# Two-band attention and a spectral filter on eight cores: transposes and output products cut into row tiles of 64 partitions, and a new order of residuals, late weights and end

## The chip, the cores and the metric

The kernel runs on the 8 cores of one Trainium2 chip. Image b of four is on the cores 2b and 2b + 1, each of which produces one half of its columns; no core writes to another. The metric is the device time of the slowest core in microseconds (us). Engines are named as in the profile: PE is TensorE (matmuls and transposes), PEld its weight loads, DVE is VectorE, ACT is ScalarE, POOL is GpSimd, SP is the engine that issues the DMAs.

## The reference, cut to what matters

```python
for _ in range(2):                        # Haar wavelet, two levels
    w = dwt2(cur); hps.append(w[..., 32:]); cur = w[..., :32]
cur = cur + 0.25 * axial_mhsa(cur, lp)    # low band, 32 x 32
for l in (1, 0):                          # coarse level 32 x 32, fine level 64 x 64
    mixed = einsum('gd,bhwdc->bhwgc', mix_ws[l], hps[l].reshape(B, H, W, 3, 32))
    att = axial_mhsa(mixed, hp)           # three high bands as a batch
    cur = idwt2(concat([cur, hps[l] + gain[l] * att]))

def axial_mhsa(x, p):                     # 4 heads of 32
    for axis in (columns, rows):
        X = layernorm(x); Q, K, V = X @ wq + bq, X @ wk + bk, X @ wv + bv
        A = softmax(Q @ K.T * 32 ** -0.5) # along the axis
        x = (A @ V) @ wp + bp
    return x

trend = moving_average(cur, 25)           # along one image axis
out = trend + irfft(modes_mixed(rfft(cur - trend)[:64], w_real + 1j * w_imag))
```

## The kernel before

Everything is float32. The attention is cut into 48 units, each of four lines (fine columns, coarse columns, coarse rows) or eight half lines (rows). `SEGMENTS` (line 63) gives their order: 16 fine column units, 8 coarse column units, 8 fine column units, 4 coarse row units, 12 fine row units. A unit is fine where a line has 64 positions, coarse where it has 32. Two column units, or one row unit, share a pair of token tiles.

A loop over `n` runs 48 steps on every engine in the same order, and each engine works on several units at once. On PE a step n is `unit_step` (line 1316):

- `scores(n)` (L1249): 32 products of 32 x 64 tiles into the four banks of `ps_score`. It waits until DVE has read the scores of unit n - 1 (`s_sub`) and until ACT has copied the transposed weights of unit n - 2 out of `ps_score` (`s_ptc`).
- `queries(n + 1)` (L1220), and where a pair begins `transposed_tokens` (L1204).
- `outputs(n - 3, 0)` (L1311): heads 0 and 1 of the attended values `u_t` of unit n - 3 times the output weights `w_out`, 128 x 132 each.
- `transposed_weights(n - 1)` (L1265): the softmax weights `prob` of unit n - 1 are transposed in blocks of 128 x 128 into the banks 0 and 1 of `ps_score`, eight for a fine unit and four for a coarse one. It waits for the exponentials of unit n - 1 and until DVE has read the banks 0 and 1 of unit n (`s_sub`).
- `outputs(n - 3, 1)`: heads 2 and 3.
- `attended(n - 2)` (L1293): weights times values, tiles of 64 x 32 or 32 x 32.

A product of float32 operands is two MATMUL instructions with a weight load each in the trace, a transpose is one. So a fine step has 64 MATMULs for the scores, 8 for the queries, 2 for tokens, 4 + 4 for the outputs, 8 transposes, and 16 or 32 for the attended values.

ACT copies out of PSUM: the queries (`q_t`), the tokens (`z_t`), the transposed weights (`prob_t`, L951, for a fine unit in two halves, one after each four transposes, `copy_transposed`), the attended values (`u_t`), and runs the exponentials (L1052). DVE takes the maximum and subtracts it (L769 and L771, twice a fine unit), and divides the outputs by the softmax sum (`scale_heads(n - 3)`, L794 and L799). POOL adds the four heads (L655, L662). SP stores the result to DRAM and loads the row tiles from it.

`w_out` is diagonal in blocks of 32 rows by 33 columns, so of 128 x 132 elements a quarter is not zero. It holds centered weights for the column units; the row units need the uncentered ones, and `late_weights` (L1019) copies them in: for the high bands four copies by ACT in step 35 (`LATE_WEIGHT_STEPS`, line 150), behind the exponentials of that step. The output product of unit 33 in step 36 waits for them (`s_wlate`).

At the end (PE from line 1348, DVE from line 916) four more things are interleaved with the last units: the products of the spectral part (`mode_dft_product` L1181 and `spectral_product` L1192, eight MATMULs each for four channels), the trend that DVE adds to them (`add_trend`, L752), the fine residuals (`add_attention`, L861: attention that came back from DRAM, times a gain, plus the band), and the last synthesis (`last_columns`, L869) with the final products (L1377). On DVE the order is

```python
dve.wait_ge(s_fload[0], 16 * 4)
add_attention(0).then_inc(s_fres, 1)
scale_heads(STEPS - 3)
dve.wait_ge(s_fload[1], 16 * 4)
dve.wait_ge(s_highmove, 32)
add_attention(1).then_inc(s_fres, 1)
scale_heads(STEPS - 2)
scale_heads(STEPS - 1)
```

where `s_fload[1]` counts the loads of the second band's attention.

Of the kernel before, what the change touches and what calls it, by code (L numbers as in the profile page):

```python
# [16 lines left out]
ALU = mybir.AluOpType  # L17
# [6 lines left out]
PART = 128  # L24
# [15 lines left out]
AUG = CH + 1  # L40
HEAD_OUT = UNITS * AUG
GROUPS = CH // 4
# [107 lines left out]
LATE_WEIGHT_STEPS = {21: (LOW, (0, 1)), 22: (LOW, (2, 3)), 35: (HIGH, (0, 1, 2, 3))}  # L150
# [34 lines left out]
def half_image(nc, t):  # L185
# [3 lines left out]
    with ctx:  # L189
# [75 lines left out]
        head_pairs = sb("head_pairs", [PART, 256])  # L265
        by_head = sb("by_head", [PART, 2, 512])
# [313 lines left out]
        def _(pool):  # L580
# [66 lines left out]
            def sum_of_heads(u):  # L647
# [5 lines left out]
                span = 2 * PART  # L653
                heads = by_head[:, u % 2, 0:2 * span]
                nc.gpsimd.tensor_tensor(head_pairs[:, 0:span], heads[:, 0:span], heads[:, span:2 * span], ALU.add).then_inc(s_pairsum, 1)  # L655
# [3 lines left out]
                to = lines(out_ring[:, p % 2, 0:PART])  # L659
                if not seg.rows:  # L660
                    to = out_ring[:, p % 2].rearrange("p (cp g c) -> p cp g c", cp=2, c=CH)[:, u - first_unit(p)]
                nc.gpsimd.tensor_tensor(to, lines(head_pairs[:, 0:PART]), lines(head_pairs[:, PART:span]), ALU.add).then_inc(s_outc, 1)  # L662
# [22 lines left out]
        def _(dve):  # L685
# [69 lines left out]
            def scores_less_max(u):  # L755
# [5 lines left out]
                if u >= 2:  # L761
                    dve.wait_ge(s_pt, 2 * (u - 1))
# [92 lines left out]

            def add_attention(band, chans=slice(0, CH)):
# [15 lines left out]
            def unit_step(n):  # L872
                if segment_of(n):
                    scores_less_max(n)
# [51 lines left out]
            heads = by_head[:, (STEPS - 1) % 2, 0:4 * PART]  # L926
            dve.wait_ge(s_scaled, STEPS)
            dve.wait_ge(s_outc, STEPS - 1)
            nc.vector.tensor_tensor(head_pairs[:, 0:2 * PART], heads[:, 0:2 * PART], heads[:, 2 * PART:], ALU.add).then_inc(s_pairsum, 1)
            dve.wait_ge(s_pairsum, STEPS)  # L930
            dve.wait_ge(s_store[(PAIRS - 1) % 2], stored(PAIRS - 3))
            nc.vector.tensor_tensor(out_ring[:, (PAIRS - 1) % 2, 0:PART], head_pairs[:, 0:PART], head_pairs[:, PART:2 * PART], ALU.add).then_inc(s_outc, 1)


            for g in range(HEAD_GROUPS, GROUPS - 2):
                add_trend(g)
# [215 lines left out]
        def _(pe):  # L1152
# [70 lines left out]
            def scores(u):  # L1223
# [9 lines left out]
                if u >= 2:  # L1233
                    pe.wait_ge(s_ptc, 2 * (u - 1))
# [186 lines left out]
```

## Time and profile before

| | us |
|---|---|
| median of 3 runs | 290.4 (289.56 to 290.54) |
| the profiled execution | 289.49 |
| its span on the slowest core (core 4) | 287.7 (all cores 285.0 to 287.7) |
| PE busy / DVE / ACT / POOL | 256.6 / 223.6 / 191.0 / 139.0 |

The span runs from the first to the last instruction of the slowest core; the 1.8 us between it and the execution's own time lie around it. Busy times are the sums of an engine's instructions, and matmuls overlap, so they say where work is dense and not what ends the time. In the timeline a row merges neighbouring instructions of one kind: start, time from the first's start to the last's end, engine, line, operation, destination and sources, tile, count, and in brackets what the engine waited for. In the chain of waits a piece is the time from its start to the next piece.

### The profile page before, as it was taken

Reading aid. Unit: us, or ns where it says so; the run is one execution under the profiler, and the core shown is the slowest. Engines: PE = TensorE matmul, PEld = TensorE weight load, DVE = VectorE, ACT = ScalarE, POOL = GpSimd, SP = SyncE. Lnnn points to the kernel's source line nnn. Section 1 sums busy time; section 2 is a strip of 40 time slices with the busy share of each in tenths; the row PEclk is TensorE's granted clock in tenths of the full one; section 3 lists DMA queues with packets and bytes.
Section 4 is the critical chain, followed back from the end, with each engine's and each line's share of the span. In section 5 each row is a group of like instructions: output and inputs, shape, how many; then the busy total and the mean of one; then the engine's idle time right before and its main releaser. Section 6 shows DMA issues by size and latency. Waiting matters only on the chain.

```text
span 287.7 us, 13668 instructions; the slowest of 8 cores (285.0 to 287.7 us)
## 1 busy us (share of the span) xinstructions
PE 256.6 (89%) x5736; PEld 222.9 (77%) x5736; DVE 223.6 (78%) x424; ACT 191.0 (66%) x398; POOL 139.0 (48%) x226
## 2 busy tenths in 40 slices
PE   0794799999899999899999999999889999984994
PEld 0684777878688887788888888898778888873993
DVE  1899899999889979676779787566578999973464
ACT  2854577788977787467667778766677878772031
POOL 4473445666534654366336545664456656341100
PEclk9999599999999999999999999999999999999699
DMA  6970000641101010111012212222112312132204
GB/s 133 230 132 2 5 2 2 116 70 16 21 11 22 15 23 9 23 16 19 12 27 49 47 33 45 48 41 60 30 33 73 53 33 38 32 67 39 37 11 146
DMA packets 36968, 13.09 MB, mean 46 GB/s; under 512 B 32075, under 2 KB 34635, under 8 KB 36908
## 3 DMA queue, kind: packets, MB, share of 16 engines
q1 hardware_dynamic: 36908, 12.22, 21.9%
q8 instruction: 46, 0.75, 1.2%
q14 instruction: 14, 0.11, 0.2%
HBM read 6.71 MB, written 4.19 MB: 38 GB/s over the span
## 4 chain that ended last, share of the span: by engine, by line
PE 75%; DVE 10%; issue 5%; ACT 3%; DMA 3%; POOL 1%; SPq 1%; DVEq 0%; POOLq 0%
PE ps_pair L1220 17%; PE ps_out L1311 15%; PE ps_score L1265 14%; PE ps_score L1249 13%; PE ps_pair L1293 11%; PE ps_pair L1204 3%; DMA x_rows<-in_x 2%; PE ps_pair L1192 2%; DVE mixed_fine L698 2%; DVE high L690 1%; PE ps_score L1181 1%; DMA x_rows<-fine_out 1%; DVE high L720 1%; DVE row_sums L869 1%; ACT prob L1052 1%
## 5 line engine op out<-in xcount | busy, mean ns | idle before, releaser
L1311 PE MATMUL ps_out<-w_out,u_t 128*128 128x132 f32 x384 | 59.9, 281 | 4.7 <-DVE by_head L799 4.0
L951 ACT ACTIVATE prob_t<-ps_score 128x512 f32<-128x512 f32 x84 | 46.3, 595 | 23.8 <-PE ps_score L1265 23.7
L769 DVE TENSOR_REDUCE row_max<-ps_score 128x8 f32<-128x512 f32 x72 | 49.3, 685 | 15.6 <-PE ps_score L1249 15.0
L1220 PE MATMUL ps_pair<-z_t,w_score 128*128 128x128 f32 x384 | 54.8, 286 | 2.3 <-issue 1.4
L1311 PEld LDWEIGHTS ps_out<-w_out,u_t 128*128 128x128 f32 x384 | 51.2, 193 | 5.4 <-issue 5.3
L1249 PEld LDWEIGHTS ps_score<-z_t,q_t 32*64 32x64 f32 x3072 | 38.3, 132 | 21.0 <-issue 20.6
L1220 PEld LDWEIGHTS ps_pair<-z_t,w_score 128*128 128x128 f32 x384 | 46.8, 192 | 6.5 <-issue 2.1
L771 DVE TENSOR_TENSOR prob<-ps_score,row_max 128x512 f32<-128x512 f32 x72 | 49.8, 691 | 2.5
L1249 PE MATMUL ps_score<-z_t,q_t 32*64 32x64 f32 (+1 forms) x3072 | 44.8, 230 | 6.4 <-issue 2.3
L1265 PE MATMUL ps_score<-wide_in,prob 128*128 128x128 f32 x336 | 46.1, 278 | 4.1 <-DVE prob L771 1.5
L1052 ACT ACTIVATE prob<-prob 128x1024 f32<-128x1024 f32 (+1 forms) x48 | 45.0, 938 | 0.9 <-DVE prob L771 0.8
L951 ACT ACTIVATE u_t<-ps_pair 128x512 f32<-128x512 f32 x48 | 28.7, 597 | 23.3 <-PE ps_pair L1293 23.2
L1265 PEld LDWEIGHTS ps_score<-wide_in,prob 128*128 128x128 f32 x336 | 37.7, 143 | 7.6 <-issue 5.4
L655 POOL TENSOR_TENSOR head_pairs<-by_head 128x256 f32<-128x256 f32 x47 | 35.1, 747 | 14.0 <-DVE by_head L799 14.0
L951 ACT ACTIVATE q_t<-ps_pair 128x512 f32<-128x512 f32 x48 | 28.6, 596 | 14.7 <-PE ps_pair L1220 14.4
L1293 PE MATMUL ps_pair<-prob_t,values 64*32 64x256 f32 (+3 forms) x1280 | 36.9, 296 | 0.5 <-ACT z_t L1037 0.5
L645 POOL TENSOR_TENSOR z<-x_centered,x_rstd 128x256 f32<-128x256 f32 x16 | 10.0, 628 | 52.1 <-ACT x_rstd L1084 52.1
L799 DVE TENSOR_TENSOR by_head<-ps_out,recip 128x512 f32<-128x512 f32 x48 | 33.2, 691 | 1.7
L614 POOL TENSOR_TENSOR values<-z,ones_column 128x256 f32<-128x256 f32 x32 | 19.8, 620 | 20.2 <-PE ps_pair L1293 20.0
L1293 PEld LDWEIGHTS ps_pair<-prob_t,values 64*32 64x32 f32 (+1 forms) x1280 | 19.4, 105 | 6.6 <-issue 0.8
L662 POOL TENSOR_TENSOR out_ring<-head_pairs 128x128 f32<-128x128 f32 x47 | 21.4, 455 | 5.6
L794 DVE RECIPROCAL recip<-ps_out 128x16 f32<-128x16 f32 x48 | 12.1, 253 | 14.2 <-PE ps_out L1311 14.0
(106 smaller groups left out, 288.0 us busy)
## 6 DMA issues: line engine op xcount, KB each, us to landing
x_rows<-in_x SPq DMA_DIRECT2D x8, 256.0 KB, 6.8
fine<-out_ring SPq DMA_DIRECT2D x48, 32.0 KB, 2.0
x_in<-fine SPq DMA_DIRECT2D x24, 64.0 KB, 2.6
out<-row_diffs SPq DMA_DIRECT2D x4, 256.0 KB, 2.6
fine_out<-out_ring SPq DMA_DIRECT2D x48, 16.0 KB, 1.5
x_rows<-fine_out SPq DMA_DIRECT2D x12, 64.0 KB, 3.0
coarse_rows<-low SPq DMA_DIRECT2D x4, 128.0 KB
x_rows<-high SPq DMA_DIRECT2D x2, 256.0 KB, 4.3
```

The source lines that it names most:

```text
L655: nc.gpsimd.tensor_tensor(head_pairs[:, 0:span], heads[:, 0:span], heads[:, span:2 * span], ALU.add).then_inc(s_pairsum, 1)
L662: nc.gpsimd.tensor_tensor(to, lines(head_pairs[:, 0:PART]), lines(head_pairs[:, PART:span]), ALU.add).then_inc(s_outc, 1)
L769: nc.vector.tensor_reduce(most[:, slots], src[:, slots], AX.X, ALU.max).then_inc(s_max, 1)
L771: nc.vector.tensor_tensor(dst[:, slots], src[:, slots], wide[:, slots], ALU.subtract).then_inc(s_sub, 1)
L799: nc.vector.tensor_tensor(by_head_bank, outs[:, :, :, 0:CH], by_bank.unsqueeze(3).to_broadcast([PART, 2, 2 * UNITS, CH]), ALU.mult).then_i ...
L951: copy = lambda out, src, scale=1.0: nc.scalar.activation(out, src, ACT.Copy, scale=scale)
L1052: nc.scalar.activation(part, part, ACT.Exp).then_inc(s_exp, 1)
L1220: last = mm(out, w_score[:, g.weights, head], tokens, start=True, stop=True)
L1249: last = mm(ps_score[rows, s, to:to + g.length], q_t[chans, u % 2, asking], z_t[chans, p % 2, keys], start=True, stop=True)
L1265: last = nc.tensor.transpose(ps_score[:, half, PART * k:PART * (k + 1)], prob[:, u % 2, col:col + PART], identity)
L1293: last = mm(to, values[keys, p % VALUES, CHUNK * cp + s], prob_t[keys, u % 2, asked], start=True, stop=True)
L1311: last = mm(ps_out[:, head // 2, HEAD_OUT * (head % 2):HEAD_OUT * (head % 2 + 1)], u_t[:, u % 2, PART * head:PART * (head + 1)], w_out[:, ...
```

## The change

The change does these things:

- A transpose of 128 x 128 becomes two of 64 partitions each: partitions 0 to 63 of `prob` go to bank 0 of `ps_score`, partitions 64 to 127 to bank 1, each 128 x 64. A fine unit has 16 of them instead of 8, a coarse one 8 instead of 4. Only the last counts `s_pt` up, and ACT copies the whole unit in one instruction, which puts the halves in place.
- An output product of 128 x 132 (one head) becomes two of 64 partitions and 66 columns, one in each bank of `ps_out`; the blocks left out are zeros. The order of the results in `ps_out` changes, and the sums over heads on POOL and DVE follow it.
- On PE all outputs of unit n - 3 come ahead of the transposes of unit n - 1.
- The four copies of the late high weights go from ACT to DVE, to the beginning of step 35.
- At the end, DVE scales the heads of unit 45 ahead of the first residual and takes the second residual out of the units into the trend sums; PE computes the outputs of unit 46 ahead of the attended values of unit 47; ACT copies one spectral product later.

```diff
-                heads = by_head[:, u % 2, 0:2 * span]
-                nc.gpsimd.tensor_tensor(head_pairs[:, 0:span], heads[:, 0:span], heads[:, span:2 * span], ALU.add).then_inc(s_pairsum, 1)
+                heads = by_head[:, u % 2].rearrange("p (b h f) -> p b h f", b=2, h=2)
+                pairs = head_pairs.rearrange("p (b f) -> p b f", b=2)
+                nc.gpsimd.tensor_tensor(pairs, heads[:, :, 0], heads[:, :, 1], ALU.add).then_inc(s_pairsum, 1)
...
-                    dve.wait_ge(s_pt, 2 * (u - 1))
+                    dve.wait_ge(s_pt, u - 1)
...
+            def late_high_weights():
+
+                dve.wait_ge(s_out, SEGMENTS[3].end)
+                for part in range(UNITS):
+                    rows, cols = slice(CH * part, CH * (part + 1)), slice(AUG * part, AUG * part + CH)
+                    nc.vector.tensor_copy(w_out[rows, HIGH, :, cols], heads_of(high_weights[rows])).then_inc(s_wlate, 1)
...
             def unit_step(n):
+                if n == HIGH_WEIGHT_STEP:
+                    late_high_weights()
                 if segment_of(n):
                     scores_less_max(n)
...
+            scale_heads(STEPS - 3)
             dve.wait_ge(s_fload[0], 16 * 4)
             add_attention(0).then_inc(s_fres, 1)
-            scale_heads(STEPS - 3)
-            dve.wait_ge(s_fload[1], 16 * 4)
-            dve.wait_ge(s_highmove, 32)
-            add_attention(1).then_inc(s_fres, 1)
             scale_heads(STEPS - 2)
             scale_heads(STEPS - 1)
...
             for g in range(HEAD_GROUPS, GROUPS - 2):
+                if g == HEAD_GROUPS + 2:
+                    dve.wait_ge(s_fload[1], 16 * 4)
+                    dve.wait_ge(s_highmove, 32)
+                    add_attention(1).then_inc(s_fres, 1)
                 add_trend(g)
...
-                banks = 2 if segment_of(u).fine else 1
-                for bank in range(banks):
-                    act.wait_ge(s_pt, 2 * u + bank + 3 - banks)
-                    copy(prob_t[:, u % 2, BLOCK * bank:BLOCK * (bank + 1)], ps_score[:, bank]).then_inc(s_ptc, 3 - banks)
+                act.wait_ge(s_pt, u + 1)
+                size = segment_of(u).columns
+                copy(prob_t[:, u % 2, 0:size].rearrange("p (k upper q) -> p upper k q", upper=2, q=HALF),
+                     ps_score[:, 0:2, 0:size // 2].rearrange("p upper (k q) -> p upper k q", q=HALF)).then_inc(s_ptc, 1)
...
-                for half in range(2 if g.fine else 1):
-                    for k in range(4):
-                        col = BLOCK * half + PART * k
-                        last = nc.tensor.transpose(ps_score[:, half, PART * k:PART * (k + 1)], prob[:, u % 2, col:col + PART], identity)
-                    last.then_inc(s_pt, 1 if g.fine else 2)
+
+                for k in range(g.columns // PART):
+                    for upper in range(2):
+                        rows = slice(HALF * upper, HALF * (upper + 1))
+                        last = nc.tensor.transpose(ps_score[:, upper, HALF * k:HALF * (k + 1)], prob[rows, u % 2, PART * k:PART * (k + 1)],
+                                                   identity[rows, rows])
+                last.then_inc(s_pt, 1)
...
-                for head in range(2 * bank, 2 * bank + 2):
-                    last = mm(ps_out[:, head // 2, HEAD_OUT * (head % 2):HEAD_OUT * (head % 2 + 1)], u_t[:, u % 2, PART * head:PART * (head + 1)],
-                              w_out[:, g.weights, head], start=True, stop=True)
-                if bank:
-                    last.then_inc(s_out, 1)
+                for head in range(HEADS):
+                    for k in range(2):
+                        rows = slice(HALF * k, HALF * (k + 1))
+                        last = mm(ps_out[:, k, PAIR_OUT * head:PAIR_OUT * (head + 1)], u_t[rows, u % 2, PART * head:PART * (head + 1)],
+                                  w_out[rows, g.weights, head, PAIR_OUT * k:PAIR_OUT * (k + 1)], start=True, stop=True)
+                last.then_inc(s_out, 1)
...
                 if segment_of(n - 3):
-                    outputs(n - 3, 0)
+                    outputs(n - 3)
                 if segment_of(n - 1):
                     transposed_weights(n - 1)
-                if segment_of(n - 3):
-                    outputs(n - 3, 1)
                 if segment_of(n - 2):
                     attended(n - 2)
...
             transposed_weights(STEPS - 1)
-            outputs(STEPS - 3, 0)
-            outputs(STEPS - 3, 1)
+            outputs(STEPS - 3)
             attended(STEPS - 2)
             mode_dft_product(HEAD_GROUPS + 1)
+            outputs(STEPS - 2)
             attended(STEPS - 1)
-            for u in (STEPS - 2, STEPS - 1):
-                outputs(u, 0)
-                outputs(u, 1)
+            outputs(STEPS - 1)
```

PE in one step of the fine row units, before (names and tiles are those of the program: output, operands, output tile, count of products):

```order
L1249 MATMUL ps_score<-z_t,q_t 64x64 x32
L1220 MATMUL ps_pair<-z_t,w_score 128x128 x4
L1204 MATMUL ps_pair<-wide_in,z 128x128 x2
L1311 MATMUL ps_out<-w_out,u_t 128x132 x2
L1265 MATMUL ps_score<-wide_in,prob 128x128 x8
L1311 MATMUL ps_out<-w_out,u_t 128x132 x2
L1293 MATMUL ps_pair<-prob_t,values 32x4x32 x16
```

and the same step in the changed kernel, whose lines are numbered some 14 to 18 higher:

```order
L1263 MATMUL ps_score<-z_t,q_t 64x64 x32
L1234 MATMUL ps_pair<-z_t,w_score 128x128 x4
L1218 MATMUL ps_pair<-wide_in,z 128x128 x2
L1329 MATMUL ps_out<-w_out,u_t 128x66 x8
L1280 MATMUL ps_score<-wide_in,prob 128x64 x16
L1309 MATMUL ps_pair<-prob_t,values 32x4x32 x16
```

The outputs stand in one group ahead of the transposes, and between the transposes and the next scores only the attended values are left.

DVE at the end, from the last subtraction of a maximum on, before:

```order
L771 TENSOR_TENSOR prob<-ps_score,row_max 128x512
L794 RECIPROCAL recip<-ps_out 128x16
L799 TENSOR_TENSOR by_head<-ps_out,recip 128x512
L861 SCALAR_TENSOR_TENSOR x_rows<-x_rows,high 64x1024
L794 RECIPROCAL recip<-ps_out 128x16
L799 TENSOR_TENSOR by_head<-ps_out,recip 128x512
L861 SCALAR_TENSOR_TENSOR x_rows<-x_rows 64x1024
L794 RECIPROCAL recip<-ps_out 128x16
L799 TENSOR_TENSOR by_head<-ps_out,recip 128x512
L794 RECIPROCAL recip<-ps_out 128x16
L799 TENSOR_TENSOR by_head<-ps_out,recip 128x512
L929 TENSOR_TENSOR head_pairs<-by_head 128x256
```

and in the changed kernel, from the first scaling of heads behind that subtraction on:

```order
L802 TENSOR_TENSOR by_head<-ps_out,recip 128x512
L871 SCALAR_TENSOR_TENSOR x_rows<-x_rows,high 64x1024
L797 RECIPROCAL recip<-ps_out 128x16
L802 TENSOR_TENSOR by_head<-ps_out,recip 128x512
L797 RECIPROCAL recip<-ps_out 128x16
L802 TENSOR_TENSOR by_head<-ps_out,recip 128x512
L939 TENSOR_TENSOR head_pairs<-by_head 128x256
L943 TENSOR_TENSOR out_ring<-head_pairs 128x128
L755 TENSOR_TENSOR spectral<-ps_pair,matrices 128x512 x2
L871 SCALAR_TENSOR_TENSOR x_rows<-x_rows 64x1024
L755 TENSOR_TENSOR spectral<-ps_pair,matrices 128x512 x2
```

The second residual (the second row of 64x1024, L861 before and L871 now) stood ahead of the scaling of units 46 and 47; now it follows them and two trend sums.

PE at the end, from the outputs of unit 45 on, in the changed kernel:

```order
L1329 MATMUL ps_out<-w_out,u_t 128x66 x8
L1309 MATMUL ps_pair<-prob_t,values 32x4x32 x16
L1195 MATMUL ps_score<-matrices,mode_w 128x128 x4
L1329 MATMUL ps_out<-w_out,u_t 128x66 x8
L1309 MATMUL ps_pair<-prob_t,values 32x4x32 x16
L1329 MATMUL ps_out<-w_out,u_t 128x66 x8
L1206 MATMUL ps_pair<-matrices,mode_dft 128x128 x4
```

Before, both of the last two groups of outputs stood behind the last attended values; now the outputs of unit 46 stand ahead of them.

## Rows read from the trace of the kernel before

**Rows 1.** The page: its first line, and the first of part 4, the chain.

```profile
span 287.7 us, 13668 instructions; the slowest of 8 cores (285.0 to 287.7 us)
...
PE 75%; DVE 10%; issue 5%; ACT 3%; DMA 3%; POOL 1%; SPq 1%; DVEq 0%; POOLq 0%
```

**Rows 2.** Timeline of one fine column step without tokens: PE, and ACT's copy.

```profile
163.43 0.91 PE L1249 MATMUL ps_score<-z_t,q_t 32*64 32x64 f32 x64
164.35 1.13 PE L1220 MATMUL ps_pair<-z_t,w_score 128*128 128x128 f32 x8
165.32 0.62 PE L1311 MATMUL ps_out<-w_out,u_t 128*128 128x132 f32 x4
165.90 1.06 PE L1265 MATMUL ps_score<-wide_in,prob 128*128 128x128 f32 x8
...
166.63 1.08 ACT L951 ACTIVATE prob_t<-ps_score 128x512 f32<-128x512 f32 x2 [0.51 <-PE ps_score L1265]
...
166.80 0.62 PE L1311 MATMUL ps_out<-w_out,u_t 128*128 128x132 f32 x4
167.35 0.66 PE L1293 MATMUL ps_pair<-prob_t,values 64*32 64x256 f32 x16
167.94 0.31 PE L1249 MATMUL ps_score<-z_t,q_t 32*64 32x64 f32 x8
```

**Rows 3.** Timeline: where steps 39 and 46 begin, seven steps with tokens apart.

```profile
213.66 0.31 PE L1249 MATMUL ps_score<-z_t,q_t 32*64 32x64 f32 x8
...
246.51 0.31 PE L1249 MATMUL ps_score<-z_t,q_t 32*64 32x64 f32 x8
```

**Rows 4.** Groups by line and shape: busy us, mean ns | idle before, releasers.

```profile
L1265 PE MATMUL ps_score<-wide_in,prob 128*128 128x128 f32 x336 | 46.1, 278 | 4.1 <-DVE prob L771 1.5 <-issue 1.4 <-ACT prob L1052 1.0
...
L1311 PEld LDWEIGHTS ps_out<-w_out,u_t 128*128 128x128 f32 x384 | 51.2, 193 | 5.4 <-issue 5.3
...
L1265 PEld LDWEIGHTS ps_score<-wide_in,prob 128*128 128x128 f32 x336 | 37.7, 143 | 7.6 <-issue 5.4 <-ACT prob L1052 1.2
...
L1052 ACT ACTIVATE prob<-prob 128x1024 f32<-128x1024 f32 x36 | 37.6, 1045 | 0.8 <-DVE prob L771 0.8
```

**Rows 5.** Timeline of step 11, whose scores waited for ACT's copy.

```profile
77.78 1.07 ACT L951 ACTIVATE prob_t<-ps_score 128x512 f32<-128x512 f32 x2
...
79.00 0.90 PE L1249 MATMUL ps_score<-z_t,q_t 32*64 32x64 f32 x64 [0.20 <-ACT prob_t L951]
...
79.83 0.38 PE L1220 MATMUL ps_pair<-z_t,w_score 128*128 128x128 f32 x1
```

**Rows 6.** Chain of waits: one group of spectral products, at the end.

```profile
272.53 0.89 PE ps_score L1181 x8
```

**Rows 7.** Timeline: the outputs of unit 33 in step 36.

```profile
198.94 0.69 PE L1311 MATMUL ps_out<-w_out,u_t 128*128 128x132 f32 x4 [0.68 <-ACT w_out L951]
```

**Rows 8.** Timeline of the end: PE, DVE and SP.

```profile
260.78 1.17 PE L1311 MATMUL ps_out<-w_out,u_t 128*128 128x132 f32 x8
...
263.62 1.22 DVE L861 SCALAR_TENSOR_TENSOR x_rows<-x_rows 64x1024 f32<-64x1024 f32 x1 [4.03 <-DMA x_rows<-fine_out]
...
266.00 2.10 PE L1311 MATMUL ps_out<-w_out,u_t 128*128 128x132 f32 x8 [4.05 <-DVE by_head L799]
...
267.89 1.92 PE L1192 MATMUL ps_pair<-matrices,mode_dft 128*128 128x128 f32 x8
...
269.93 1.74 SPq L516 DMA_DIRECT2D fine_out<-out_ring  x4
...
271.71 1.37 SPq L538 DMA_DIRECT2D x_rows<-fine_out  x2
...
276.87 0.42 DVE L861 SCALAR_TENSOR_TENSOR x_rows<-x_rows 64x256 f32<-64x256 f32 x1
```

**Rows 9.** Stretch: us, five engines' busy (x), granted PE clock, DMA share, GB/s.

```profile
266.00:271.00 5.00, 5.00 (x23) 5.00 (x24) 2.30 (x5) 0.00 (x0) 1.11 (x2) 0.50 0.19 30
```

**Rows 10.** Chain of waits, step 37: a gap that no wait explains.

```profile
202.35 1.40 issue
```

More of the change, by code:

```diff
@@ L41 @@
 HEAD_OUT = UNITS * AUG
+PAIR_OUT = HEAD_OUT // 2
 GROUPS = CH // 4
@@ L148 @@
 COARSE_WEIGHT_STEPS = {5: 0, 6: 1, 7: 2, 8: 3}
[L150 removed]
+LATE_WEIGHT_STEPS = {21: (LOW, (0, 1)), 22: (LOW, (2, 3))}
+HIGH_WEIGHT_STEP = 35
 HEAD_GROUPS = len(SPECTRAL_STEPS)
@@ L658, in sum_of_heads @@
                 pool.wait_ge(s_pairsum, u + 1)
[L659 to L662, printed above, removed]
+                first = 0 if seg.rows else PART * (u - first_unit(p))
+                to = out_ring[:, p % 2, first:first + PART].rearrange("p (b f) -> p b f", b=2)
+                nc.gpsimd.tensor_tensor(to, pairs[:, :, 0:HALF], pairs[:, :, HALF:PART], ALU.add).then_inc(s_outc, 1)
             def unit_step(n):
@@ L914, in _ @@
                 unit_step(n)
+            scale_heads(STEPS - 3)
             dve.wait_ge(s_fload[0], 16 * 4)
             add_attention(0).then_inc(s_fres, 1)
[L918 to L921 removed]
             scale_heads(STEPS - 2)
             scale_heads(STEPS - 1)
[L926 removed]
+            heads = by_head[:, (STEPS - 1) % 2].rearrange("p (b h f) -> p b h f", b=2, h=2)
+            pairs = head_pairs.rearrange("p (b f) -> p b f", b=2)
             dve.wait_ge(s_scaled, STEPS)
             dve.wait_ge(s_outc, STEPS - 1)
[L929 removed]
+            nc.vector.tensor_tensor(pairs, heads[:, :, 0], heads[:, :, 1], ALU.add).then_inc(s_pairsum, 1)
             dve.wait_ge(s_pairsum, STEPS)
             dve.wait_ge(s_store[(PAIRS - 1) % 2], stored(PAIRS - 3))
[L932 removed]
+            to = out_ring[:, (PAIRS - 1) % 2, 0:PART].rearrange("p (b f) -> p b f", b=2)
+            nc.vector.tensor_tensor(to, pairs[:, :, 0:HALF], pairs[:, :, HALF:PART], ALU.add).then_inc(s_outc, 1)
             for g in range(HEAD_GROUPS, GROUPS - 2):
+                if g == HEAD_GROUPS + 2:
+                    dve.wait_ge(s_fload[1], 16 * 4)
+                    dve.wait_ge(s_highmove, 32)
+                    add_attention(1).then_inc(s_fres, 1)
                 add_trend(g)
@@ L1021, in late_weights @@
                 rows, cols = slice(CH * part, CH * (part + 1)), slice(AUG * part, AUG * part + CH)
-                act.wait_ge(s_out, SEGMENTS[1 if st == LOW else 3].end)
-                src = high_weights[rows] if st == HIGH else low_weights[rows, PART:2 * PART]
-                copy(w_out[rows, st, :, cols], by_head(src)).then_inc(s_wlate, 1)
+                act.wait_ge(s_out, SEGMENTS[1].end)
+                copy(w_out[rows, st, :, cols], by_head(low_weights[rows, PART:2 * PART])).then_inc(s_wlate, 1)
             def copy_mode_dft(g):
@@ L1294, in attended, with outputs @@
                 last.then_inc(s_u, 1)
-            def outputs(u, bank):
+            def outputs(u):
                 g = segment_of(u)
```

9 lines of the change are left out of this document (4 added, 5 removed).

## The prediction

> **What bounds the kernel now.** I read the page's first line and its chain of waits first: PE holds 75% of the chain and "issue" 5% [rows 1]. The median of 290.4 is 0.9 us above the profiled execution's 289.49, against which I work; 0.3% is also 0.9 us, about what a measurement of this kernel can tell from no change. Then I went through PE's timeline step by step. A fine column step without tokens runs from scores to scores without a gap, 167.94 - 163.43 = 4.51 us [rows 2]; seven row steps with tokens take (246.51 - 213.66) / 7 = 4.69 us each [rows 3]. So the middle is bound by PE's own order of work, with ACT's copy of the transposed weights only just beside it: the copy ends at 166.63 + 1.08 = 167.71, the next scores start at 167.94 [rows 2]. Of the 36 fine units, 16 steps with tokens and 8 without go at that pace; three stand at the ends, and nine already wait for DVE or ACT. The 12 coarse units are shorter. The last stretch is another regime: PE waits 4.05 us there, and then runs at a granted clock of 0.50, the lower level of 1.2 GHz [rows 8, 9].
>
> **The fine step after the change.** The outputs now stand ahead of the transposes. Between the last transpose and the next scores only the attended values are left, which took 167.94 - 167.35 = 0.59 us [rows 2], while a copy takes 1.07 [rows 2, 5]. Today the copy's first half runs behind four transposes, and the outputs of heads 2 and 3 cover the second. So the copy comes onto the path: the scores of the next step will wait for ACT, as they did in step 11 [rows 5]. I add up the new cycle.
>
> - Scores held by the copy, to the queries: 79.83 - 79.00 = 0.83 [rows 5].
> - Queries: 165.32 - 164.35 = 0.97 [rows 2].
> - The turn from 128 x 128 to row tiles, which the trace does not show. Lower bound 0.09, from outputs to attended values: an overlap of 165.48 - 165.32 = 0.16 between two full groups falls to 167.42 - 167.35 = 0.07 [rows 2]. Upper bound 0.24, from scores to queries: no overlap at 164.34, and the eight queries need 0.97 where eight products of that size need 0.89 [rows 2, 6]. I take 0.18, nearer the upper, as the products behind it load 128 columns like the queries.
> - Outputs: 16 MATMULs on two tiles, 8 rounds. A round has half the columns of w_out, but still loads 128 columns of `u_t`; loads of products take 193 ns on average, of transposes 143 [rows 4]. I charge a round like a full product, 8 in 0.89 [rows 6], so 0.87. If columns alone count, 0.45; if two tiles' loads go one after another, 1.8.
> - Transposes: 16 with half the columns on two tiles. Before, eight took 166.80 - 165.90 = 0.90 [rows 2]. Side by side they take half, 0.46. For it speaks that 64 score products on tiles of 32 x 64 need only 0.91, 14 ns each against 112 for a transpose, where half as many columns alone would make 56 [rows 2]. Upper bound 0.93.
> - The last transpose ends some 0.16 after the next group could start, ACT begins 0.10 later, the copy of 1024 columns takes 1.04 (exponentials of that width 1.045 [rows 4], two halves 1.07 [rows 5]), and 79.00 - 78.85 = 0.15 go by until the scores [rows 5].
>
> Sum: 0.83 + 0.97 + 0.18 + 0.87 + 0.46 + 0.16 + 0.10 + 1.04 + 0.15 = 4.76 us, 0.25 longer than 4.51. With tokens (two more products of 0.11) it is 4.98, 0.29 longer than 4.69. PE's own work does fall, from 0.58 + 0.55 + 0.90 = 2.03 for outputs and transposes [rows 2] to 1.33; what the uncovered copy costs is more than these 0.70. 8 x 0.25 + 16 x 0.29 = **+6.6 us**. The nine waiting steps I cost at nothing: what they wait for is longer than the 0.29; if that cover were gone, 9 x 0.29 = 2.6 more.
>
> The Trainium skill ("TensorEngine Tiling (Array Packing)", Key Properties) says that a change of tiling mode drains TensorE, which speaks against this change, since it adds a turn to every step. The overlap that falls to 0 between scores and queries agrees [rows 2]. By that rule the sum below holds; without it rival 1 would.
>
> **Coarse steps.** Their transposes wait for DVE's subtraction: all transposes together idle 4.1 us, 1.5 of it put down to DVE [rows 4]. With the outputs ahead that wait is covered, and the copy of 512 columns hides behind attended values of about 1.0. **-1.5**, bounds 0 and -4.1.
>
> **Late weights.** The outputs of unit 33 waited 0.68 us for ACT [rows 7]. On DVE the copies come at the start of step 35, ahead of DVE's own wait for the scores. **-0.7**; if DVE is late by them, 0.
>
> **The end.** DVE waited 4.03 us for the second residual's load, took 1.22 for it, and only then scaled unit 46; so PE's last outputs waited until 266.00 [rows 8]. That load is the last thing in the chain that a reorder can pass by. After the change the outputs of unit 46 are ahead of the last attended values: they ended at 260.78 + 1.17 = 261.95, now 0.59 earlier, at 261.4. Scaling takes 266.00 - 264.84 = 1.16 from DVE's free moment to PE's start, so unit 47 starts at 262.5: -3.5. The clock's fall came behind the wait; without it I take the upper level (2.4 GHz). Then the outputs need 0.87 + 0.18 instead of 267.89 - 266.00 = 1.89, and the next spectral products 0.89 [rows 6] instead of 1.71, 1.71 and 1.02: -0.84 - 1.77. Together **-6.1**; if the clock stays down, -3.5. The second residual (1.22) now falls into DVE's free time of about 1.1 between trend sums, ahead of the work on the image at 276.87 [rows 8]. Next late could be the load of the last pair: its store was issued at 269.93, its last load's issue ended at 273.08, and DVE took it by 276.87 [rows 8], so 3.2 to 6.9 us after the store. The new store stands at 262.5 + 1.05 + 1.16 + 0.5 = 265.2, its data at 268.4 to 272.1; DVE wants it at 270.8. So 0 to 1.3 of the gain may be lost; I take 0.
>
> **Instructions.** PE gets 720 more MATMULs (8 for each of 48 units' outputs, 8 for each of 36 fine and 4 for each of 12 coarse transposes) and as many loads. Gaps that no wait explains ("issue") hold 5% of the chain [rows 1], some 14.4 us, one of them 1.40 long in step 37, among small MATMULs [rows 10]. Most are the short steps from engine to engine, which the change leaves alone; of the long ones I let an eighth more instructions make +0.5. Bounds: 0, and +3.6 if all of it grows by a quarter, twice the share of the instructions.
>
> **Sum:** 6.6 - 1.5 - 0.7 - 6.1 + 0.5 = -1.2 us: 288.3 for the profiled execution, **289.2** against the median. With the bounds of turns (24 x (0.06 to -0.09)), coarse steps and gaps this case lies within about 286 and 292.5, and both signs are in it.
>
> **Rivals.**
>
> 1. *No price for the turn from queries to outputs.* If row tiles start as a full group does, 0.18 x 24 = 4.3 us go: 284.9. For it: two full groups overlap by 0.16. Against it: both turns that the trace shows lose overlap [rows 2].
> 2. *The outputs halve too.* If loads of 128 columns hide, the group takes 0.45: another 0.42 x 24 = 10, to 279. For it: loads overlap PE's work. Against it: loads of products take longer than those of transposes [rows 4], which a hidden load need not. The Trainium skill (the same page, Theoretical Speedup) puts two row tiles at up to twice the speed, which would be this case.
> 3. *Row tiles one after another (slower).* If both tiles of a transpose, in their own banks, do not run at once, the group stays at 0.87 to 0.9, the copy starts 0.43 later, and each of 24 steps grows by that: +10.3, to 299.5. It decides from 0.46 + 1.2 / 24 = 0.51 us of the group on. Against it speak the score products [rows 2].
> 4. *Instruction supply.* If finer instructions take the gaps to the upper bound, +3.6 instead of +0.5: 292.3, slower. For it: the 1.40 us lie in a step of the middle, with nothing late by the trace [rows 10]; against it, one gap is no pattern. It decides from 1.7 us of added gaps on.
> 5. The change does not do what it says: in the listed order the groups stand as told, so only the copy in one piece could differ; I give it nothing of its own.
>
> **How the numbers follow.** My sum 0.47, rival 1 0.13, rival 2 0.07, rival 3 0.13, rival 4 0.20. Left out of the range are rivals 2 and 3, together 0.20: from 283.0 (rival 1 with the better bounds) to 295.0 (rival 4 with the worse). The sum's own range alone is 286 to 292.5. Faster by over 0.3% (under 289.5): 0.56 of the sum's case, rivals 1 and 2, a tenth of rival 4, 0.48. Within: 0.29 of the sum's case and a fifth of rival 4, 0.17. Slower: the rest, with rival 3, 0.35.
>
> **What the changed profile would show.** Right: in steady steps the scores' idle time is put down to ACT's `prob_t`, a step takes 4.76 and 4.98, the outputs' 16 MATMULs 0.87, the transposes' 0.46; the outputs in step 36 start without a wait; the last outputs wait under 1 us, and the granted clock stays near 1.00 where it was 0.50 [rows 9]. Wrong: outputs of 0.45, transposes of 0.9, scores that wait for nothing, "issue" in the chain well over its 5%, or a wait for `fine_out` that moves to the work on the image.

## The result, and the profile after

The changed kernel takes 300.28 us (299.06 to 301.48, four runs) against 289.98 of the kernel before on the same chip: 1.036 times, 95% interval 1.030 to 1.043. It is slower where 1.2 us less was forecast, and outside the range. Some executions of each kernel take some per cent longer, with a lower granted clock on one die or both; times here and below are medians of the others. The profiled execution took 299.28 us, with a span of 297.5 on core 6 (rows 1 show 287.7). The page of the changed kernel, its first line and the first two of part 4, the chain:

```profile
span 297.5 us, 15024 instructions; the slowest of 8 cores (291.8 to 297.5 us)
...
PE 68%; ACT 13%; issue 6%; DVE 5%; DMA 3%; SPq 2%; POOL 1%; ACTq 0%; POOLq 0%
PE ps_pair L1234 17%; PE ps_out L1329 16%; PE ps_score L1263 15%; ACT prob_t L966 11%; PE ps_score L1280 8%; PE ps_pair L1309 4%; PE ps_pair L1218 2%; DMA narrow_in<-in_narrow 2%; PE ps_score L1195 2%; SPq L520 2%; PE ps_out L1206 1%; DVE row_sums L879 1%; PE ps_pair L1174 1%; DMA x_rows<-fine_out 1%; DVE prob L774 1%
```

ACT's copy, which was not among the chain's lines of 1% and more, now holds 11% of it. The timeline shows why, PE and ACT in a fine column step without tokens of the changed kernel (answers to rows 2):

```profile
159.63 0.90 PE L1263 MATMUL ps_score<-z_t,q_t 32*64 32x64 f32 x64 [0.67 <-ACT prob_t L966]
160.46 1.16 PE L1234 MATMUL ps_pair<-z_t,w_score 128*128 128x128 f32 x8
161.55 1.11 PE L1329 MATMUL ps_out<-w_out,u_t 64*128 64x66 f32 x16
162.49 0.67 PE L1280 MATMUL ps_score<-wide_in,prob 64*128 64x64 f32 x16
163.09 0.66 PE L1309 MATMUL ps_pair<-prob_t,values 64*32 64x256 f32 x16
163.26 1.02 ACT L966 ACTIVATE prob_t<-ps_score 128x1024 f32<-128x1024 f32 x1 [1.00 <-PE ps_score L1280]
164.43 0.39 PE L1263 MATMUL ps_score<-z_t,q_t 32*64 32x64 f32 x18 [0.68 <-ACT prob_t L966]
```

The step takes 164.43 - 159.63 = 4.80 us, before 4.51; the scores wait 0.67 for the copy. That is the forecast almost to the number. It is worth some 6 us, though, and the kernel lost 10 with an end that is shorter. So I cut all cores' PE timelines at the first scores of steps 0, 17, 25, 33, 39 and 47. In us, mean of the eight cores (e1 to e12 are the experiments below, where padding is explained):

| | to step 0 | 0-16 fine | 17-24 coarse columns | 25-32 fine | 33-38 rows | 39-46 fine rows | end |
|---|---|---|---|---|---|---|---|
| before | 23.9 | 82.1 | 37.6 | 37.4 | 31.8 | 37.4 | 36.6 |
| changed | 23.7 | 84.2 | 41.5 | 39.7 | 30.9 | 41.3 | 33.2 |
| before, new end (e3) | 23.9 | 82.0 | 37.4 | 37.4 | 32.2 | 37.4 | 31.9 |
| before, 152 padded (e9) | 24.0 | 82.4 | 37.0 | 37.6 | 29.3 | 37.4 | 34.7 |
| before, 208 padded (e10) | 23.7 | 81.4 | 37.0 | 37.5 | 30.6 | 46.1 | 35.7 |
| changed, 80 padded (e12) | 23.8 | 86.0 | 35.4 | 40.1 | 31.6 | 41.8 | 32.3 |

Fine steps add 2.1 and 2.3 where 2.4 and 2.0 were forecast. Not forecast: coarse column steps, in which the outputs' new order should have saved, add 3.9, and the last fine steps 3.9 in place of 2.3. PE's timeline of coarse step 20 in the changed kernel:

```profile
122.02 0.84 PE L1263 MATMUL ps_score<-z_t,q_t 32*64 32x32 f32 x62
123.62 0.30 PE L1263 MATMUL ps_score<-z_t,q_t 32*64 32x32 f32 x2 [0.75 <-issue]
123.84 1.16 PE L1234 MATMUL ps_pair<-z_t,w_score 128*128 128x128 f32 x8
...
127.44 0.28 PE L1263 MATMUL ps_score<-z_t,q_t 32*64 32x32 f32 x8
```

The scores halt after 62 of 64 MATMULs for 0.97 us, with no wait named (the row's 0.75 counts from the modelled end; a gap here is the time from the start of one PE instruction to the start of the next). I numbered PE's instructions (MATMULs, weight loads and waits) in order of their start. Between 100 and 255 us the eight cores of the changed kernel have 39 gaps of over 0.95 us, and **all 39 stand ahead of an instruction whose number leaves 187 divided by 256**. In the kernel before there are 25: 17 at such places, and one on each core in step 47, at another number. The sum of gaps over 0.1 us at these places, from 100 to 262 us, is 3.6 us per core before (2.1 to 4.4) and 9.6 after (7.3 to 11.2). The page's part 3 (queue, packets, MB, share of 16 engines) has a row whose packets fit that spacing, first before, then changed:

```profile
q8 instruction: 46, 0.75, 1.2%
```

```profile
q8 instruction: 51, 0.84, 1.2%
```

11864 PE instructions before make 46 packets, 13256 now 51: one packet of 16 KB for about 256 instructions. On core 6 the last packet ahead of the gap above ran from 121.38 to 122.31; PE's last instruction started at 122.65, the next at 123.62, 1.31 us behind the packet's end. This holds everywhere: in all fourteen traces, from 100 to 262 us, the 351 gaps of over 0.95 us at these places end 1.0 to 1.6 us behind the end of such a packet, and of the 2619 places with a gap under 0.1 none stands nearer than 1.06 behind one. By these times PE waits there for the next block of its instructions. In the changed kernel the packet ahead of such a gap started 1.7 to 3.5 us after PE had passed the place before.

The Trainium skill ("Advanced Engine Details and Errata", ISA Cache) gives cache lines of 16 KB, 256 instructions. The spacing and the size of the packets here agree. The Trainium skill ("Runtime: NRT & Kernel Launch", Instruction fetch mechanics) calls the cost of crossing such a block mostly hidden. Here the gaps come to 3.6 us per core before and 9.6 after, and the measurement decides.

A gap can cost more than itself: on core 6 the granted clock fell to 0.50, the lower level, behind one of 1.69 us that ended at 215.80. Stretches of the changed kernel (columns as in rows 9):

```profile
214.00:219.00 5.00, 3.52 (x84) 2.99 (x78) 2.52 (x4) 2.48 (x6) 2.71 (x5) 0.79 0.21 46
219.00:224.00 5.00, 4.77 (x125) 4.11 (x124) 1.96 (x5) 2.97 (x5) 1.48 (x3) 0.50 0.02 4
224.00:229.00 5.00, 4.63 (x73) 3.96 (x72) 3.42 (x7) 1.74 (x3) 1.60 (x4) 0.69 0.25 65
```

Between the two levels that is some 10 us at 0.50. Between 40 us and step 47 the clock fell on five of the changed kernel's cores (for 3 to 10 us) and on two of the kernel before, each time behind a gap of 1.48 us or more; but two gaps of 1.75 were followed by no fall. The five cores reached step 47 after 262.4 us on average, the other three after 259.5, though these three had the longer gaps in sum.

### The profile page after: what moved, and what is told of

It is laid out like the page before. It is cut to its first block, busy times and chain, and to the rows that moved or that the text cites. A ratio compares the mean times of both kernels' runs of the same rounds, so it can differ in the third digit from the quotient of the medians.

```text
span 297.5 us, 15024 instructions; the slowest of 8 cores (291.8 to 297.5 us)
## 1 busy us (share of the span) xinstructions
PE 248.0 (83%) x6456; PEld 213.2 (72%) x6456; DVE 223.3 (75%) x428; ACT 185.0 (62%) x358; POOL 138.8 (47%) x226
## 4 chain that ended last, share of the span: by engine, by line
PE 68%; ACT 13%; issue 6%; DVE 5%; DMA 3%; SPq 2%; POOL 1%; ACTq 0%; POOLq 0%
PE ps_pair L1234 17%; PE ps_out L1329 16%; PE ps_score L1263 15%; ACT prob_t L966 11%; PE ps_score L1280 8%; PE ps_pair L1309 4%; PE ps_pair L1218 2%; DMA narrow_in<-in_narrow 2%; PE ps_score L1195 2%; SPq L520 2%; PE ps_out L1206 1%; DVE row_sums L879 1%; PE ps_pair L1174 1%; DMA x_rows<-fine_out 1%; DVE prob L774 1%
## 5 line engine op out<-in xcount | busy, mean ns | idle before, releaser
L966 ACT ACTIVATE prob_t<-ps_score 128x1024 f32<-128x1024 f32 (+1 forms) x48 | 44.0, 917 | 47.5 <-PE ps_score L1280 47.4
L1263 PEld LDWEIGHTS ps_score<-z_t,q_t 32*64 32x64 f32 x3072 | 40.0, 134 | 45.9 <-issue 45.6
L1263 PE MATMUL ps_score<-z_t,q_t 32*64 32x64 f32 (+1 forms) x3072 | 46.3, 233 | 29.0 <-ACT prob_t L966 20.4
L1234 PE MATMUL ps_pair<-z_t,w_score 128*128 128x128 f32 x384 | 57.5, 295 | 1.6 <-issue 1.0
L1329 PE MATMUL ps_out<-w_out,u_t 64*128 64x66 f32 x768 | 55.1, 283 | 0.9 <-ACT u_t L966 0.8
L1329 PEld LDWEIGHTS ps_out<-w_out,u_t 64*128 64x128 f32 x768 | 48.3, 192 | 8.4 <-issue 5.4
L1234 PEld LDWEIGHTS ps_pair<-z_t,w_score 128*128 128x128 f32 x384 | 48.4, 197 | 4.9 <-issue 1.9
L966 ACT ACTIVATE q_t<-ps_pair 128x512 f32<-128x512 f32 x48 | 28.6, 596 | 31.0 <-PE ps_pair L1234 30.9
L802 DVE TENSOR_TENSOR by_head<-ps_out,recip 128x512 f32<-128x512 f32 x48 | 33.2, 692 | 1.7
L1280 PE MATMUL ps_score<-wide_in,prob 64*128 64x64 f32 x672 | 30.6, 229 | 2.6 <-DVE prob L774 1.8
L1280 PEld LDWEIGHTS ps_score<-wide_in,prob 64*128 64x128 f32 x672 | 28.7, 152 | 3.3 <-issue 3.1
L632 POOL TENSOR_TENSOR x_centered<-mixed_fine,x_shift 128x256 f32<-128x256 f32 x12 | 9.7, 809 | 21.0 <-issue 15.7
```

Of the source, the lines that this page charges most:

```text
L802: nc.vector.tensor_tensor(by_head_bank, outs[:, :, :, 0:CH], by_bank.unsqueeze(3).to_broadcast([PART, 2, 2 * UNITS, CH]), ALU.mult).then_i ...
L966: copy = lambda out, src, scale=1.0: nc.scalar.activation(out, src, ACT.Copy, scale=scale)
L1234: last = mm(out, w_score[:, g.weights, head], tokens, start=True, stop=True)
L1263: last = mm(ps_score[rows, s, to:to + g.length], q_t[chans, u % 2, asking], z_t[chans, p % 2, keys], start=True, stop=True)
L1280: last = nc.tensor.transpose(ps_score[:, upper, HALF * k:HALF * (k + 1)], prob[rows, u % 2, PART * k:PART * (k + 1)], identity[rows, rows])
L1329: last = mm(ps_out[:, k, PAIR_OUT * head:PAIR_OUT * (head + 1)], u_t[rows, u % 2, PART * head:PART * (head + 1)], w_out[rows, g.weights, h ...
```

## The experiments

**Moving the places alone.** Small transposes of 32 x 32 (two PE instructions each) go into a part of PSUM that is overwritten later; all other work stays. In the first two runs they stand ahead of step 0:

```diff
             weight_products(LOW)
+            for _ in range(40):   # e4: 104
+                nc.tensor.transpose(ps_u[0:CH, 0:CH], identity[0:CH, 0:CH], identity[0:CH, 0:CH])
```

The changed kernel with 80 instructions more: 

> The changed kernel with 40 small transposes (32 x 32, 80 instructions of PE with their loads) in PE's idle time at the start; nothing else moves. Theory A, instruction supply: every gap of PE above 0.95 us between 100 and 260 us in the changed kernel lies at an instruction whose number is 187 modulo 256, and such places stand in the dense scores of the coarse column steps 20 to 24. 80 instructions more ahead of them move these places into the attended values or transposes, where PE is slower than the supply: the gaps at these places fall from about 10 us to 3 to 5 per core, and the time from 300.3 to 293 to 296. Rival B, the gaps belong to the place in the program (a late q_t, a wait that the profile does not name): gaps stay in the scores of steps 20 to 24, time 299 to 301.

Measured (e1): 295.0 us, 1.014 times the kernel before (1.006 to 1.021); gaps 5.9 us per core, steps 17 to 24 35.5 us, in a profiled execution of 298.9. Theory A by place and time, though more of the gaps is left than its 3 to 5.

The kernel before with 208 more: 

> The kernel before with 104 small transposes (208 instructions of PE) in the idle time at the start, nothing else. Theory A, instruction supply: the places at every 256 instructions move into the dense scores of more steps, gaps there rise from 2.3 to 4.6 us per core to 8 to 11, and the time from 290.0 to 294 to 297, with no change of the work. Rival B: gaps belong to the place in the program: 290 within 1 us.

Measured (e4): 301.1 us, 1.033 (1.028 to 1.039), gaps 10.7 us. That is more than theory A's 294 to 297, but the first scores also came 4.3 us later. So the padding went into steps 0 and 1, where PE waits:

```diff
+                if n in (0, 1):
+                    for _ in range(38):   # e10: 52, e12: 20
+                        nc.tensor.transpose(ps_out[0:CH, 1, 0:CH], identity[0:CH, 0:CH], identity[0:CH, 0:CH])
                 if segment_of(n - 1):
                     transposed_weights(n - 1)
```

> The kernel before with 76 small transposes (152 instructions of PE) in steps 0 and 1, where PE waits anyway, so that the first scores are not later; the work of the 48 units is as before. Theory A, the places at every 256 instructions: gaps there fall from 3.6 us per core to under 1.5, most of it in steps 17 to 24 and 33 to 38; the time falls from 290.5 by 2.5 to 4, to 286.5 to 288. Rival B, no effect of place: 290 to 291.5.

> As the run before this, with 104 small transposes (208 instructions) in steps 0 and 1. Theory A: the places fall into the scores of steps 38 to 46, gaps of 9 to 12 us per core, steps 39 to 46 take 44 to 47 us in place of 37.4, the time 296 to 299, with the first scores where they were. Rival B: 290 to 291.5.

Measured: with 152 instructions (e9) 285.5 us, 0.982 (0.972 to 0.992), gaps 1.0 us; with 208 (e10) 299.2 us, 1.026 (1.014 to 1.038), gaps 9.9 us, steps 39 to 46 46.1 us, the first scores where they were. Theory A in both, with times 1.0 below and 0.2 above its ranges. Fifty-six PE instructions that do nothing make more than 10 us. The second run's PE in steps 38 and 39 (core 1, its slowest):

```profile
204.78 0.68 PE L1249 MATMUL ps_score<-z_t,q_t 32*64 32x64 f32 x39
206.75 0.35 PE L1249 MATMUL ps_score<-z_t,q_t 32*64 32x64 f32 x10 [1.29 <-issue]
207.04 1.16 PE L1220 MATMUL ps_pair<-z_t,w_score 128*128 128x128 f32 x8
...
210.74 0.85 PE L1249 MATMUL ps_score<-z_t,q_t 32*64 32x64 f32 x56
212.82 0.34 PE L1249 MATMUL ps_score<-z_t,q_t 32*64 32x64 f32 x8 [1.23 <-issue]
```

The work is that of rows 3, at 4.69 us a step without a gap; here it is 6. The place moves on by some products a step and stays in the scores or just behind them until step 46. The first run gained more than its gaps lost (2.6): 1.9 us of it stand in the end. There PE's last outputs waited 2.9 to 3.3 us instead of 3.7 to 4.6, and the granted clock around it fell to 0.50 on three cores, before on all eight. Why the wait was shorter is not settled.

> The changed kernel with 40 small transposes (80 instructions) in steps 0 and 1, so that the first scores are not later. Theory A: as with the same 80 instructions ahead of the first step, steps 17 to 24 take 35.5 us in place of 41.5, and without the later start the time is 293 to 295. That the coarse steps are then shorter than the 37.6 of the kernel before by some 2 is what the order of the outputs gives there. Rival B: steps 17 to 24 stay above 40, the time at 299 to 301.

Measured (e12): 295.6 us, 1.016 (1.007 to 1.025); gaps 5.6. Coarse step 20 of this run:

```profile
122.72 0.86 PE L1263 MATMUL ps_score<-z_t,q_t 32*64 32x32 f32 x64
123.60 1.13 PE L1234 MATMUL ps_pair<-z_t,w_score 128*128 128x128 f32 x8
...
127.30 0.32 PE L1263 MATMUL ps_score<-z_t,q_t 32*64 32x32 f32 x12
```

The gap is gone, the step 4.58 in place of 5.42, and steps 17 to 24 take 35.4 us as expected. The time misses its range by 0.6, as other places now have gaps: 2.3 us in steps 0 to 16, where the changed kernel had 0.2.

**The copy that nothing covers.** Outputs in two halves again, around the transposes:

```diff
...
-                    outputs(n - 3)
+                    outputs(n - 3, (0, 1))
                 if segment_of(n - 1):
                     transposed_weights(n - 1)
+                if segment_of(n - 3):
+                    outputs(n - 3, (2, 3))
```

> The changed kernel with the outputs in two halves again, heads 0 and 1 ahead of the transposes, heads 2 and 3 behind them; row tiles, copy in one piece and the end as in the change. Theory A, the copy that nothing covers makes the fine steps longer: outputs of 0.47 us come between transposes and attended values, scores still begin about 1.34 us after the transposes' end, so a fine column step takes 4.3 to 4.4 us in place of 4.80 (before 4.51) and the time falls by about 24 x 0.45 = 11 us from 300.3, to 288 to 291, less or more by what the gaps at every 256 instructions do in the new order. Rival B, the turn to row tiles makes the steps long: another turn is not added by this order, steps stay at 4.7 to 4.8 and the time within 2 us of 300.3.

Measured (e2): 290.9 us, 1.003 (0.998 to 1.008), gaps 11.1. PE in a fine column step (core 5):

```profile
164.04 0.92 PE L1263 MATMUL ps_score<-z_t,q_t 32*64 32x64 f32 x64 [0.23 <-ACT prob_t L966]
...
168.50 0.51 PE L1263 MATMUL ps_score<-z_t,q_t 32*64 32x64 f32 x32 [0.23 <-ACT prob_t L966]
```

4.46 us, just above theory A's 4.3 to 4.4: the copy was the cause, and 0.23 of the wait is left. Where there are no gaps this kernel is faster than the kernel before (80.5 us for 82.1 in steps 0 to 16, 36.7 for 37.4 in steps 25 to 32); in the coarse column steps 5.3 us of gaps hide it (42.4 for 37.6). Cutting the copy's wait the other way, scores of banks 2 and 3 first:

```diff
-                if u >= 2:
-                    pe.wait_ge(s_ptc, u - 1)
-                for group in range(g.groups):
+                for late, group in [(late, group) for late in range(2) for group in range(g.groups)]:
+                    if late and group == 0 and u >= 2:
+                        pe.wait_ge(s_ptc, u - 1)
...
-                            for s in range(CHUNK):
+                            for s in ((0, 1) if late else (2, 3)):
```

> The changed kernel with the scores in two passes: first banks 2 and 3, which the transposed weights do not use, then the wait for ACT's copy, then banks 0 and 1. Theory A (what is long in a fine step is the copy that nothing covers, 0.67 us of wait ahead of the scores): half of the scores, about 0.45, comes under the copy, a fine step falls from 4.80 to 4.35 to 4.45 (from 5.01 to 4.55 to 4.65 with tokens), the time from 300.3 to 290 to 293 if the gaps at every 256 instructions stay as they are. Rival B: two banks at a time use half of the tiles, so that the scores take 1.3 in place of 0.9: nothing gained, 299 to 301.

Measured (e8): 293.3 and 296.8 us in two executions, 1.013 (1.003 to 1.023); fine steps 4.50 and 4.76, so 0.30 and 0.25 less, between A and B. The scores of core 0 and what follows them:

```profile
167.17 1.35 PE L1262 MATMUL ps_score<-z_t,q_t 32*64 32x64 f32 x64
168.45 1.16 PE L1234 MATMUL ps_pair<-z_t,w_score 128*128 128x128 f32 x8
```

They start without a wait, but the two passes, with what is left of the wait between them, take 1.28 us in place of 0.83. Then the split outputs were padded (56 transposes ahead of step 0):

> The changed kernel with the outputs in two halves around the transposes (291.9 us, gaps at the places of every 256 instructions 11.1 us per core) and 56 small transposes (112 instructions of PE) at the start. Theory A: the gaps fall to 3 to 5 us, the time to 283 to 286. Rival B: 290 to 292.

Measured (e6): 296.2 and 294.7 us in two executions, gaps 11.2: theory A fell here, and the time is above rival B's too. Coarse steps lost their gaps (36.2 us), but now the fine steps had them, behind the scores and queries in the transposes (core 5):

```profile
159.09 0.49 PE L1282 MATMUL ps_score<-wide_in,prob 64*128 64x64 f32 x9
160.61 0.40 PE L1282 MATMUL ps_score<-wide_in,prob 64*128 64x64 f32 x7 [1.03 <-issue]
```

**The price of a turn.** Outputs alone in row tiles, order and transposes as before:

```diff
...
-                    last = mm(ps_out[:, head // 2, HEAD_OUT * (head % 2):HEAD_OUT * (head % 2 + 1)], u_t[:, u % 2, PART * head:PART * (head + 1)],
-                              w_out[:, g.weights, head], start=True, stop=True)
+                    for k in range(2):
+                        rows = slice(HALF * k, HALF * (k + 1))
+                        last = mm(ps_out[:, k, PAIR_OUT * head:PAIR_OUT * (head + 1)], u_t[rows, u % 2, PART * head:PART * (head + 1)],
+                                  w_out[rows, g.weights, head, PAIR_OUT * k:PAIR_OUT * (k + 1)], start=True, stop=True)
```

> The kernel before with the outputs alone in row tiles of 64 partitions, still in two halves around the transposes of 128 x 128; order, copies, late weights and end as before. A step now turns between tile sizes four times more than not at all between queries and attended values: into and out of the outputs, twice. Theory A (the changed kernel's trace: queries to outputs grew from 0.97 to 1.09 by the turn, eight row-tile rounds of outputs take 0.94 for what took 0.58 + 0.55): a turn costs about 0.1, the outputs' halves 0.47, a fine column step 4.51 - 0.19 + 3 x 0.12 = 4.65 to 4.75. Theory B (turn free, only the queries wait): 4.35 to 4.45. Theory C (every turn drains for 0.24): 4.9 or more.

Measured (e7): 310.4 us, 1.066 (1.057 to 1.074), gaps 9.1. PE in a fine column step (core 6):

```profile
178.77 0.91 PE L1251 MATMUL ps_score<-z_t,q_t 32*64 32x64 f32 x64
179.69 1.13 PE L1222 MATMUL ps_pair<-z_t,w_score 128*128 128x128 f32 x8
180.75 0.66 PE L1315 MATMUL ps_out<-w_out,u_t 64*128 64x66 f32 x8
181.35 1.09 PE L1267 MATMUL ps_score<-wide_in,prob 128*128 128x128 f32 x8
182.37 0.66 PE L1315 MATMUL ps_out<-w_out,u_t 64*128 64x66 f32 x8
182.96 0.66 PE L1295 MATMUL ps_pair<-prob_t,values 64*32 64x256 f32 x16
183.55 0.70 PE L1251 MATMUL ps_score<-z_t,q_t 32*64 32x64 f32 x40
```

4.78 us, 0.03 above theory A's range. Queries, outputs and transposes each grow by about 0.1 (1.06 for 0.97, 0.60 for half of 0.94, 1.02 for 0.90). The Trainium skill ("TensorEngine Tiling (Array Packing)", Key Properties) says that a change of tiling mode drains TensorE. A price of about 0.1 us a turn agrees.

**The end alone.** The change's new lines on DVE, PE and ACT behind the loop, in the kernel before, without row tiles: 

> The kernel before with the end of the change alone: DVE scales unit 45 ahead of the first residual, the second residual goes into the trend sums, PE has the outputs of unit 46 ahead of the last attended values, ACT copies one spectral product later. Theory A (the prediction's term): -6.1 us, 283.9 from 290.0. Theory B (what the changed kernel's trace shows, 4.4 us less from the last scores to the end, and a wait of 0.8 for the last load of the attention): -4 to -5, 285 to 286. Rival C: the load of the last pair becomes the bound at once and gives most back: -2 or less, 288 or above.

Measured (e3): 286.7 us, 0.984 (0.978 to 0.991); from step 47 on 4.7 us less. Theory B by the stage; the time is 0.7 above its range.

**Padding on that.** 

> The kernel before with the new end (as in the run with the end alone, 286.7 us) and 76 small transposes (152 instructions of PE) in the idle time at the start. Theory A: with the pace of PE's instructions from the traces of the first runs, this shift puts most of the places at every 256 instructions outside the dense scores: the gaps there fall from 3.7 us per core to 1.5 to 2.5, the time to 284 to 286. Rival B: the gaps cannot be steered, what is gained at one place comes back at another: 286 to 288.

Measured (e5): 285.8 us, 0.981 (0.977 to 0.986), gaps 0.7; the first scores 2.8 us later took most of the gain. With the padding in steps 0 and 1 and the late weights on DVE (the change's `late_high_weights`): 

> The kernel before with the change's end, its late weights on DVE, and 76 small transposes in steps 0 and 1; no row tiles, old order of outputs and transposes. Sum of the parts measured so far: gaps -3, end -4.3, late weights -0.7: 282 to 283.5. If the end and the gaps overlap (both with the clock at the end): 284 to 286.

Measured (e11): **282.7 us, 0.971 (0.961 to 0.981)**, with gaps of 0.9: as summed, and faster than both kernels, without a row tile.

## Why the prediction was wrong

- **Fine steps: right in sum.** 4.80 and 5.01 for the forecast 4.76 and 4.98, with the copy on the path. That the sum fits is partly luck, as errors inside cancelled: the turn 0.12 (0.18), the outputs 0.94 (0.87), the transposes to the attended values 0.60 (0.46), from there to the scores 1.34 (1.45). The outputs gained little from halved columns, so rival 2 fell; the transposes did run side by side (0.60 for 0.90), so rival 3 fell, and it is chance that its 299.5 is near the time. The group's 0.60 does lie above the 0.51 from which that rival was to decide; it did not, as the copy's part came out shorter.
- **Coarse steps: right in number, by luck, and covered up.** Free of long gaps, steps 17 to 24 take 35.4 (e12) against 37.0 (e9): -1.6 in eight of the steps for which -1.5 was forecast. But the 1.5 read from rows 4 is one wait in step 1:

```profile
31.62 1.94 PE L1265 MATMUL ps_score<-wide_in,prob 128*128 128x128 f32 x8 [1.48 <-DVE prob L771]
```

The changed kernel still has it, with 1.81. What fell are the coarse steps without tokens (by 0.33 each) and the first with tokens (0.55). In one of them in e9 (core 2) the transposes' loads begin at 121.66, right behind DVE's subtraction, which ends at 121.59; so the wait was there, and rows 4 did not show it. The changed kernel shows +3.9 in these steps: its gaps there are 5.8 us, before 1.0.
- **Late weights: right.** In the changed kernel the outputs of unit 33 follow the tokens of step 36 without a wait (0.68 before, rows 7); with the copies on DVE (e11) steps 33 to 38 take 28.4, without (e9) 29.3.
- **The end: over-sized.** -6.1 forecast, -4.7 alone (e3), -3.4 in the change. The last outputs wait 0.76 us, and the clock behind them is at its upper level, as forecast. PE in the changed kernel, and two stretches:

```profile
277.65 1.11 PE L1329 MATMUL ps_out<-w_out,u_t 64*128 64x66 f32 x16 [0.76 <-ACT u_t L966]
...
266.00:270.00 4.00, 3.28 (x88) 2.90 (x87) 3.20 (x6) 1.05 (x2) 0.91 (x2) 0.76 0.50 110
...
275.00:280.00 5.00, 4.24 (x78) 3.71 (x77) 2.80 (x6) 1.49 (x3) 2.95 (x4) 1.00 0.17 27
```

But in the first stretch the clock falls, for 3.4 us here and on four other cores, where in e3 it fell on none; that is part of why the change gains less here than e3. And of the transfer, at 0 to 1.3 us, I took 0. DVE:

```profile
286.74 0.42 DVE L871 SCALAR_TENSOR_TENSOR x_rows<-x_rows 64x256 f32<-64x256 f32 x1 [0.81 <-DMA x_rows<-fine_out]
```

The chain of waits shows the way there:

```profile
276.46 0.46 POOL out_ring L665
...
276.94 0.30 SPq L520
...
282.49 0.44 SPq L520
...
282.97 1.52 DMA fine_out<-out_ring
284.50 2.21 DMA x_rows<-fine_out
```

From POOL's sum on, SP issues one DMA after another, 0.47 us each, until 282.93: the row of issues is the next bound, not PE.
- **Instructions: the step that failed.** +0.5, bounds 0 and +3.6, against +6.0 us of gaps per core and a fallen clock behind some. The mechanism was rival 4, at a price outside its own bound. I scaled the gaps by the count of instructions; but with 1.3% more the gaps are 1.0 us in place of 3.6 (e9), and with 1.8% more 9.9 (e10). What counts is where each 256th instruction falls. In the changed kernel a coarse column step has 262 instructions with its waits, 267 with tokens, so the place moves by only 6 or 11 a step and stays in the scores, or just behind them, for seven steps. The fine steps 25 to 32 have it in the scores too, without a gap. There the scores had waited 0.67 for the copy; whether that is the reason is not shown, as steps 39 to 46 of the kernel before have the place in the scores with neither a wait nor a gap.

With +6.0 for the gaps and -3.4 for the end the forecast's sum is +7.0; the cores' mean span rose by 7.7, from 286.8 to 294.5. The slowest core's rose by 9.8, being the one whose clock stood at the lower level longest. The sign named for this rival, "issue" in the chain well over its 5%, did not show it: the chain has 6%.

In all fourteen traces, from 24 to 262 us, 326 of 1435 places in the second half of a step's scores have a gap over 0.15 us (mean 1.17), 134 of 241 in the queries (0.85), 88 of 1042 in the attended values (0.35). So a gap goes with dense work ahead of the place. When the next packet is asked for, and why it sometimes starts late, no run tells; e6 shows that a count by the density ahead does not foresee it well.

## What to carry to other kernels

Where gaps have no releaser, number the engine's instructions and look for a fixed spacing before explaining them by the place in the program. Where they have one, as here, a change that alters PE's instruction count moves every later gap, so two kernels of dense small matmuls are compared only at several paddings; here padding alone was worth from -5 to +9 us, as much as the largest parts of the change. Whether the row tiles lose at their own best padding is open: all of their kernels here still have 5.6 us of gaps or more. And PE time saved next to a copy is worth only what still covers the copy.

## What was not expected of the hardware

- Gaps of up to 1.9 us at PE instructions 256 apart in the first two kernels, which no wait names; in all traces the long ones end 1.0 to 1.6 us behind a packet of 16 KB on the instruction queue.
- Row tiles of 64 partitions shorten eight transposes of 128 x 128 by a third (0.90 to 0.60 with the turn), the output products by a sixth (eight rounds 0.94, before 0.58 + 0.55).
- Behind a gap of 1.69 us the granted clock stood at 0.50 for some 10 us; two gaps of 1.75 had no such effect.
